# A gated attention and mixture-of-experts block on one core: full expert tiles with copied weights as the stationary operand

**Profiler page.** One profiled execution on the slowest core, in us unless ns is written; L12 is line 12 of the kernel. 1 busy time (PEld: TensorE's weight loads), 2 busy tenths in 40 slices (PEclk: granted clock), 3 DMA queues, 4 the chain that ended last, 5 costly groups with the idle time before them and its releaser, 6 DMA issues.

```text
span 397.9 us, 6563 instructions
## 1 busy us (share of the span) xinstructions
PE 368.6 (93%) x2018; PEld 200.8 (50%) x2018; DVE 228.0 (57%) x819; ACT 216.8 (54%) x422; POOL 132.8 (33%) x114
## 2 busy tenths in 40 slices
PE   8859789989999999999999999999999999999950
PEld 4324478467845688558766433433443343444520
DVE  1899999999998689852737635532553350110100
ACT  3594877585762696353222476656665666432320
POOL 2201121110715332222306456543644363444231
PEclk9988999999999999999999999999999999999996
DMA  7999970184767642368323564344534453446442
GB/s 222 384 387 382 389 260 6 21 235 140 218 102 188 162 79 29 53 147 174 41 41 75 87 108 83 79 75 86 83 79 67 95 80 82 69 91 108 53 51 28
DMA packets 29353, 51.12 MB, mean 128 GB/s; under 512 B 4614, under 2 KB 7942, under 8 KB 29318
## 3 DMA queue, kind: packets, MB, share of 16 engines
q0 software_dynamic: 9920, 22.16, 33.3%
q1 hardware_dynamic: 19110, 28.40, 20.3%
q10 hardware_dynamic: 288, 0.13, 0.1%
HBM read 28.60 MB, written 22.09 MB: 127 GB/s over the span
## 4 chain that ended last, share of the span: by engine, by line
PE 65%; DMA 11%; DVE 9%; ACT 8%; issue 4%; SPq 1%; POOLq 0%; POOL 0%; DVEq 0%; ACTq 0%
PE gate_up L1314 14%; PE down L1349 13%; PE gate_up L1299 12%; DMA out_dram<-y_sb,idx 8%; PE gate_up L1308 8%; PE down L1340 4%; PE turned_x L1281 3%; ACT junk L690 3%; PE front L1262 2%; PE turned_h L1324 2%; DMA xs<-in_x_dram 2%; PE front L1173 1%; ACT x L727 1%; DMA out_dram<-y_sb,tmp 1%; ACT sim L685 1%
## 5 line engine op out<-in xcount | busy, mean ns | idle before, releaser
L1314 PE MATMUL gate_up<-w_gu,xT 128*128 x200 | 90.0, 594 | 0.0
L2042 DVE SCALAR_TENSOR_TENSOR h<-gate_up,p_t,silu 128x256 f32<-128x256 f32 x34 | 16.4, 483 | 113.0 <-ACT silu L761 104.0
L566 POOL DMA_INDIRECT out_dram<-y_sb,idx x25 | 42.4, 1697 | 71.5 <-DMA out_dram<-y_sb,idx 33.6
L1299 PE MATMUL gate_up<-xT,w_shgu 128*128 128x128 f32 x512 | 60.0, 276 | 1.1 <-ACT xT L738 1.1
L1299 PEld LDWEIGHTS gate_up<-xT,w_shgu 128*128 128x128 f32 x512 | 58.6, 192 | 3.6 <-issue 2.3
L545 POOL DMA_INDIRECT xg<-x_rows,idx x34 | 45.2, 1329 | 43.5 <-DMA x_rows<-payl 13.5
L790 ACT ACTIVATE y_sb<-down,gates 128x512 f32<-128x512 f32 x50 | 34.2, 687 | 46.0 <-PE down L1349 31.5
L1314 PEld LDWEIGHTS gate_up<-w_gu,xT 128*128 128x128 f32 x200 | 36.3, 190 | 37.3 <-issue 37.3
L1349 PE MATMUL down<-w_dn,hT 128*128 x100 | 47.3, 597 | 0.9 <-ACT hT L770 0.9
L2025 DVE COPY sim<-w_gu 128x2048 f32 x36 | 41.8, 1222 | 0.9 <-DVE oh_e L1990 0.5
L690 ACT ACTIVATE junk<-sim,probe 128x512 int8<-128x512 f32 x44 | 31.2, 712 | 16.6 <-DVE probe L1723 9.7
(11 more groups left out here) (222 smaller groups left out, 503.3 us busy)
## 6 DMA issues: line engine op xcount, KB each, us to landing
w_gu<-in_L_ffn_gate_up_w_dram SPq DMA_DIRECT2D x8, 1024.0 KB
xs<-in_x_dram SPq DMA_DIRECT2D x4, 1024.0 KB, 6.9
w_dn<-in_L_ffn_down_w_dram SPq DMA_DIRECT2D x8, 512.0 KB
out_dram<-xs SPq DMA_DIRECT2D x4, 1024.0 KB, 6.9
x_rows<-x SPq DMA_DIRECT2D x4, 1024.0 KB, 5.0
out_dram<-y_sb POOLq DMA_DIRECT2D x16, 256.0 KB, 4.5
w_gu<-in_ctx_dram SPq DMA_DIRECT2D x4, 256.0 KB, 5.4
xg<-x_rows,idx POOLq DMA_INDIRECT x34, 4.3
```

The lines of the kernel that those rows point to most:

```text
L566: G.indirect_dma_start(out=out[0:2 * N, :] if t < EARLY else out[:, :], out_offset=bass.IndirectOffsetOnAxis(ap=rows, axis=0), in_=y_at(j) ...
L1299: mm = TE.matmul(g_b[j % 2][:, f * P:(f + 1) * P], w_shgu[:, c, f * P:(f + 1) * P], xT[:, x_slot(j), c], start=(c == 0), stop=(c == DC - 1))
L1314: mm = TE.matmul(g_b[j % 2][:, :], xT[:, x_slot(j), c], w_gu[:, bass.ds(experts[n] * (DC * F2) + c * F2, F2)], start=(c == 0), stop=(c == ...
```

**Starting point.**

| what | value |
|---|---|
| TensorE (PE) busy | 368.6 us, 93% of the span |
| VectorE (DVE) busy | 228.0 us, 57% |
| ScalarE (ACT) busy | 216.8 us, 54% |
| GpSimd (POOL) busy | 132.8 us, 33% |
| PE busy in 225 to 370 us of the span, in four stretches | 35.00 of 35, 40.00 of 40, 40.00 of 40, 30.00 of 30 us |
| PE busy in 370 to 398 us | 13.80 of 28 us |
| DVE copies of expert weights, 128x2048 floats (L2025) | 36, mean 1222 ns |
| POOL scatters (L566) with plain row lists | 25, mean 1697 ns |

**Task.**

```python
def _L0_ffn_ref(hidden_states, router_w, gate_up_w, down_w, shared_gate_w, shared_up_w, shared_down_w):
    B, S, D, I, E, K = (4, 256, 512, 256, 8, 2)
    ...
    shared = jax.nn.silu(x @ shared_gate_w) * (x @ shared_up_w) @ shared_down_w
    logits = x @ router_w
    top_val, top_idx = jax.lax.top_k(logits, K)
    probs = jnp.zeros_like(logits).at[jnp.arange(T)[:, None], top_idx].set(jax.nn.sigmoid(top_val))
    xin = probs.T[:, :, None] * x[None]
    gu = jnp.einsum('etd,edf->etf', xin, gate_up_w)
    gate, up = jnp.split(gu, 2, axis=-1)
    h = jax.nn.silu(gate) * up
    expert_out = jnp.einsum('eti,eid->etd', h, down_w)
    combined = shared + expert_out.sum(axis=0)
    return combined.reshape(Bb, Ss, Dd)
...
x = x + jnp.tanh(g_xattn[0]) * _L0_xattn_ref(ctx_512, _layernorm(x, axis=-1), ...)
x = x + jnp.tanh(g_ffn[0]) * _L0_ffn_ref(_layernorm(x, axis=-1), ...)
```

**Change tried.** From tile 10 on, the 16 full tiles ("staged") go the way of the shared tiles. VectorE copies the expert's gate and up weights into `w_shgu`, whose shared weights are no longer needed by then. It also multiplies the gathered rows by their probabilities before they are turned. `up` then takes 128x128 weight blocks as the stationary operand, the h comes out turned, and `turn_h` with its copy is left out. The mixed tiles move from places 9, 11, ... 25 to 9, 12, 15, 18, 20, ... 28. From job 26 on three output buffers are used in turn instead of two; the order of scatters stays. The lists of the engines are rearranged to match.

```diff
-    MIXED = (9, 11, 13, 15, 17, 19, 21, 23, 25)
+    MIXED = (9, 12, 15, 18, 20, 22, 24, 26, 28)
...
-    Y_FROM = 100
+    Y_FROM = 26
...
+    STAGED = [t for t in range(EARLY + 1, MT) if t not in MIXED]
+    def staged(j):
+        return JOBS[j][0] == "M" and JOBS[j][1] in STAGED
+    def turned(j):
+        return is_m(j) and not staged(j)
...
# TensorE
             def turn_rows(t):
                 if t not in MIXED:
                     load_expert(t)
+                if t in STAGED:
+                    pe.wait_ge(rows_weighed, STAGED.index(t) + 1)
...
-                if kind == "S":
+                if staged(j):
+                    pe.wait_ge(full_staged, STAGED.index(n) + 1)
+                if kind == "S" or staged(j):
                     for f in range(F2 // P):
+                        if f == F2 // P // 2 and folds is not None:
+                            fold(folds)
                         for c in range(DC):
                             mm = TE.matmul(g_b[j % 2][:, f * P:(f + 1) * P], w_shgu[:, c, f * P:(f + 1) * P],
                                            xT[:, x_slot(j), c], start=(c == 0), stop=(c == DC - 1))
...
             def down(j):
                 kind, n = JOBS[j]
-                if kind == "S":
+                if turned(j):
+                    pe.wait_ge(ht_done, turned_count(j) + 1)
+                else:
                     pe.wait_ge(h_ready, j + 1)
-                else:
-                    pe.wait_ge(ht_done, m_count(j) + 1)
...
# VectorE
+            def stage_full(t):
+                k = STAGED.index(t)
+                if k == 0:
+                    dve.wait_ge(exw_in, 2 * 16 * E)
+                dve.wait_ge(gu_ps, (job_of("M", STAGED[k - 1]) if k else job_of("S", B * RT - 1)) + 1)
+                e = dve.value_load(etab[0:1, column_of(t):column_of(t) + 1], min_val=0, max_val=E - 1)
+                V.tensor_copy(w_shgu[:, :, :].rearrange("p c f -> p (c f)"),
+                              w_gu[:, bass.ds(e * (DC * F2), DC * F2)]).then_inc(full_staged, 1)
...
                 V.scalar_tensor_tensor(p_junk[:, r], xg[:, r, D:ROW], 1.0, oh_e[:, column_of(t)],
                                        ALU.mult, ALU.mult, accum_out=p_t[:, r:r + 1]).then_inc(p_ready, 1)
+                if t in STAGED:
+                    dve.wait_ge(p_ready, t + 1)
+                    V.tensor_scalar(xg[:, r, 0:D], xg[:, r, 0:D], p_t[:, r:r + 1], None, ALU.mult).then_inc(rows_weighed, 1)
...
             def gate(j):
                 dve.wait_ge(silu_ready, j + 1)
-                if is_m(j):
+                if turned(j):
...
# the end of TensorE's list
-            up(46)
+            up(46, 44)
             turn_rows(31)
             down(45)
-            turn_h(46)
             up(47)
             turn_rows(32)
             down(46)
-            turn_h(47)
             up(48)
             turn_rows(33)
             down(47)
-            turn_h(48)
             up(49)
             down(48)
-            turn_h(49)
             down(49)
# the end of VectorE's list
             gate(45)
             weight_of(31)
+            stage_full(31)
             gate(46)
             weight_of(32)
+            stage_full(32)
             gate(47)
             weight_of(33)
+            stage_full(33)
             gate(48)
             gate(49)
```

More of the change, by code:

```diff
@@ L91, in is_m, with turned_count @@
         return JOBS[j][0] == "M"
-    def m_count(j):
-        return sum(1 for kind, _ in JOBS[:j] if kind == "M")
+    STAGED = [t for t in range(EARLY + 1, MT) if t not in MIXED]
[3 more added lines that the diff above has]
+        return is_m(j) and not staged(j)
+    def turned_count(j):
+        return sum(1 for k in range(j) if turned(k))
     def x_slot(j):
@@ L354, in flamingo_gated_block @@
         fold_ps = sem("fold_ps")
+        full_staged = sem("full_staged")
+        rows_weighed = sem("rows_weighed")
         folded = sem("folded")
@@ L766, in turned_h @@
             def turned_h(j):
-                act.wait_ge(ht_ps, m_count(j) + 1)
+                act.wait_ge(ht_ps, turned_count(j) + 1)
                 if j >= 2:
@@ L989, in _ @@
             y_of(25)
-            turned_h(26)
             stage_down(1, 0)
@@ L996, in _ @@
             y_of(26)
-            turned_h(27)
             stage_down(1, 2)
@@ L1003, in _ @@
             turned_h(28)
-            stage_down(2, 0)
-            stage_down(2, 1)
-            folded_y(27)
             silu_of(29)
@@ L1009, in _ @@
             y_of(28)
-            turned_h(29)
-            stage_down(2, 2)
-            stage_down(2, 3)
+            stage_down(2, 0)
+            stage_down(2, 1)
+            folded_y(28)
             silu_of(30)
@@ L1015, in _ @@
             y_of(29)
[L1016 to L1019, removed]
+            stage_down(2, 2)
+            stage_down(2, 3)
             silu_of(31)
@@ L1023, in _ @@
             turned_h(31)
-            stage_down(3, 2)
-            stage_down(3, 3)
             silu_of(32)
@@ L1028, in _ @@
             y_of(31)
-            turned_h(32)
-            stage_down(4, 0)
-            stage_down(4, 1)
+            stage_down(3, 0)
+            stage_down(3, 1)
             folded_y(31)
@@ L1035, in _ @@
             y_of(32)
-            turned_h(33)
-            stage_down(4, 2)
-            stage_down(4, 3)
+            stage_down(3, 2)
+            stage_down(3, 3)
             silu_of(34)
@@ L1042, in _ @@
             turned_h(34)
-            stage_down(5, 0)
-            stage_down(5, 1)
-            folded_y(33)
             silu_of(35)
@@ L1048, in _ @@
             y_of(34)
-            turned_h(35)
-            stage_down(5, 2)
-            stage_down(5, 3)
+            stage_down(4, 0)
+            stage_down(4, 1)
+            folded_y(34)
             silu_of(36)
@@ L1055, in _ @@
             turned_h(36)
-            stage_down(6, 0)
-            stage_down(6, 1)
-            folded_y(35)
+            stage_down(4, 2)
+            stage_down(4, 3)
             silu_of(37)
@@ L1061, in _ @@
             y_of(36)
-            turned_h(37)
-            stage_down(6, 2)
-            stage_down(6, 3)
+            stage_down(5, 0)
+            stage_down(5, 1)
+            folded_y(36)
             silu_of(38)
@@ L1068, in _ @@
             turned_h(38)
-            stage_down(7, 0)
-            stage_down(7, 1)
-            folded_y(37)
+            stage_down(5, 2)
+            stage_down(5, 3)
             silu_of(39)
@@ L1074, in _ @@
             y_of(38)
-            turned_h(39)
-            stage_down(7, 2)
-            stage_down(7, 3)
+            stage_down(6, 0)
+            stage_down(6, 1)
+            folded_y(38)
             silu_of(40)
@@ L1081, in _ @@
             turned_h(40)
-            stage_down(8, 0)
-            stage_down(8, 1)
-            folded_y(39)
+            stage_down(6, 2)
+            stage_down(6, 3)
             silu_of(41)
@@ L1087, in _ @@
             y_of(40)
-            turned_h(41)
-            stage_down(8, 2)
-            stage_down(8, 3)
+            stage_down(7, 0)
+            stage_down(7, 1)
+            folded_y(40)
             silu_of(42)
@@ L1094, in _ @@
             turned_h(42)
-            folded_y(41)
+            stage_down(7, 2)
+            stage_down(7, 3)
             silu_of(43)
@@ L1098, in _ @@
             y_of(42)
-            turned_h(43)
+            stage_down(8, 0)
+            stage_down(8, 1)
+            folded_y(42)
             silu_of(44)
@@ L1103, in _ @@
             turned_h(44)
+            stage_down(8, 2)
+            stage_down(8, 3)
             silu_of(45)
@@ L1106, in _ @@
             y_of(44)
-            turned_h(45)
+            folded_y(44)
             silu_of(46)
@@ L1110, in _ @@
             y_of(45)
-            turned_h(46)
             silu_of(47)
@@ L1114, in _ @@
             y_of(46)
-            turned_h(47)
             silu_of(48)
@@ L1118, in _ @@
             y_of(47)
-            turned_h(48)
             silu_of(49)
             y_of(48)
-            turned_h(49)
             y_of(49)
@@ L1320, in turn_h @@
                 pe.wait_ge(h_ready, j + 1)
-                if m_count(j):
-                    pe.wait_ge(ht_done, m_count(j))
+                if turned_count(j):
+                    pe.wait_ge(ht_done, turned_count(j))
                 for c in range(IC):
@@ L1571, in _ @@
             down(25)
-            turn_h(26)
             up(27, 25)
@@ L1575, in _ @@
             down(26)
-            turn_h(27)
             up(28)
@@ L1580, in _ @@
             turn_h(28)
-            up(29, 27)
+            up(29)
             turn_rows(14)
             down(28)
-            turn_h(29)
-            up(30)
+            up(30, 28)
             turn_rows(15)
             down(29)
-            turn_h(30)
-            up(31, 29)
+            up(31)
             turn_rows(16)
@@ L1595, in _ @@
             down(31)
-            turn_h(32)
             up(33, 31)
@@ L1599, in _ @@
```

(89 more changed lines are left out.)

**Predicted.** TensorE was to bound the kernel until the last fold, the scatter chain after it: tile 28's scatter at 359.2 us, five more at 5.60 us, last at 387.2 instead of 389.50, so 2.3 us earlier: 399.3 us, range 396.8 to 402.0.

**After the run.** About level: a run takes 0.31% less time than it did.

The changed kernel took 399.42 us (median of 12 runs, 398.22 to 400.10); the kernel before, over 12 runs beside it, took 400.42 us. The ratio is 0.9969 with a 95% interval of 0.9956 to 0.9982: faster by 0.3%, inside the range and within 0.5%. The profiled execution took 399.27 us, its span is 397.5 us.

A forecast was written before the change was run, and what follows sets the result against it.

The forecast's parts named there:

- TensorE limits until the last fold, and the scatter chain after it: Whole kernel: TensorE busy without a gap until the last mixed tile is folded, then dependent scatters, one each 5.60 us.
- staging saves 0.24 us a tile, 2.9 us in twelve tiles: TensorE before the last fold: a staged tile drops turning h (0.37 us), its `up` takes 3.57 instead of 3.44 us.
- the 359.2 us: Start of tile 28's scatter, behind the last fold: 344.70 + 17.4 (three full tiles later at 5.81 us) - 2.9.
- five scatters remain at 5.60 us each: Tail after tile 28's scatter: five more scatters, not eight, the last starting at 387.2 us instead of 389.50.
- the copy fits between two `up`s: Neighbouring staged tiles: the 1.22 us weight copy should fit while TensorE does a turn and a `down`, some 2.3 us.
- a stall at neighbouring `up`s and longer scatter issues in the tail: Strongest contrary case: copies don't fit and lengthen tail issues; 0.3 us lost per staged tile gives about 404 us; slower: 0.12.

**Why the gain was smaller than predicted.**

The main cause: in the traces staging and the new places make TensorE about 3.2 us faster ahead of the last fold, but VectorE's weight copies for the last three tiles run while GpSimd issues scatters of the chain that ends the kernel. They lengthen three issues from 1.55 us to 2.2 to 2.5 us. The last scatter, forecast to start 2.3 us earlier, started 0.4 us earlier in the trace; the long issues gave back 2.0 us. With only the last three tiles put back to the old way the kernel took 397.86 us, 0.9923 of the kernel before, where the changed kernel is at 0.9969; with three copies that nobody reads put at those scatters it went back to 399.00 us, 0.9956. With the new places and the third buffer but no tile staged it took 400.04 us, 0.9979: staging all 16 tiles added nothing to that beyond the noise, while staging all but the last three did.

- **That TensorE limits until the last fold, and the scatter chain after it, held in the traced executions of the kernels before and after.** The scatter behind the last fold was forecast for 359.2 us and started at 359.16 us, and from there the chain of waits holds only scatters. It doesn't hold always: with the last three tiles put back, the traced execution was led by scatters from 257.89 us on, and with the three copies added to that kernel from 257.07 us on.
- **That staging saves 0.24 us a tile, 2.9 us in twelve tiles, was right in sum and not in its parts.** With no tile staged, but with the new places, TensorE took 139.25 us from the first mixed `up` to the last fold; staged 137.08. So staging gave 2.17 us, 0.18 us a tile, and unevenly: where full and mixed tiles alternate, 0.37 us a tile (13.38 and 13.01 us from fold to fold), but where two full tiles stand between mixed ones and the second one's `up` holds the fold, 0.12 us for both (18.86 and 18.74 us). The prediction had nothing for the new places of the mixed tiles, and these gave 1.0 us. Four of the nine folds, not one, now lie in a full tile's `up`, where one takes 0.86 us and not 1.06; that explains 0.6 us, and the rest stays open. So the 359.2 us was met by errors that nearly cancel.
- **That five scatters remain at 5.60 us each was the step that failed.** They took 6.00 us on the mean, 29.98 us in all. The 5.60 us were measured in a tail in which VectorE copied no weights, and the change puts three copies of 1.23 to 1.47 us into that tail. The last scatter started at 389.14 us, not at 387.2, against 389.50 us in the trace before.
- **That the copy fits between two `up`s failed too, by little.** The room was put at 2.3 us for a copy of 1.22 us. But the 2.3 us still had the turn of h in them (0.22 us there), which a staged tile leaves out: 2.16 us remain. And the copy began only 0.93 us after the `up` before it. In the tail each `up` started 0.14 us after its copy's end, and tiles came 6.02 and 6.20 us apart instead of 5.81. A copy of 1.90 us on ScalarE made TensorE wait 1 us and more, and one of 2.29 us on VectorE as well. Of these stalls nothing reached the end in the changed kernel, since the scatters were later still.
- **The prediction named as a risk both a stall at neighbouring `up`s and longer scatter issues in the tail.** Both happened, and the second counted. The risk was priced at 0.3 us per staged tile over all tiles; what counted was some 0.6 to 0.9 us at each of the three that met a scatter of the tail.
- **The predicted time, 399.3 us, lies beside the measured 399.42 by luck.** It was taken from 401.59 us, the median of three runs; over twelve runs the kernel before took 400.42 us. The gain was put at 2.3 us; the medians make it 1.0 us and the ratio 1.2 us. A starting time that was too high and a gain that was too large cancelled.

How the copy delays the scatter: a scatter's issue keeps GpSimd busy for 1.55 us, and a fast VectorE copy of 128x2048 floats that meets it makes it longer or not by when the two meet. Where the copy was already running when the issue began, the issue ended 1.4 to 1.5 us after the copy did: with 0.55 us of the copy left it took 2.01 us, with 0.97 us left 2.44 us. Where the copy began 0.6 to 1.2 us into the issue, the issue ended some 0.08 us after the copy, at 2.2 to 2.5 us; so it was with the three in the tail. Where the copy began in the first 0.3 us of the issue, the issue took 1.58 to 1.64 us, as at this scatter of the changed kernel ahead of its tail:

```profile
288.62 1.58 POOL L577 DMA_INDIRECT out_dram<-y_sb,idx  x1 [1.81 <-DMA out_dram<-y_sb,idx]
```

```profile
288.76 1.23 DVE L2018 COPY w_shgu<-w_gu 128x2048 f32 x1 [0.32 <-issue]
```

The form counts too. The same copy on ScalarE (1.90 us) met one issue of the tail, and one on VectorE in a form that also sums (2.29 us, about half as fast) met two; these stayed at 1.55 to 1.58 us.

The Trainium skill, page "SBUF — State Buffer", section "Who interferes with whom", says that VectorE's two-port modes, which a copy can use and the form that writes out its accumulator can't, take a pair of ports that GpSimd needs, and that the second to come waits until the first has finished; in "SBUF: two separate sides" it adds that GpSimd then cannot write its DMA descriptors. By that rule, the trace agrees as to which forms delay and as to the copies that began first: with 0.55 us of the copy left when the issue began, the issue grew by 0.46 us. Where the copy began second, the traces differ from the rule: of the three copies in the changed kernel's tail the second and third took 1.29 and 1.47 us, but the first took its usual 1.23 us and wasn't held up at all, and all three issues still ended only after their copies. An issue isn't one undivided hold in these traces.

What stays open: with the last three tiles put back, the traced execution shows issues of 2.2 to 2.6 us in the stretch of mixed tiles too, where VectorE goes on copying weights. In that trace the scatters set the pace there, so these issues may cost time as well; whether the executions that weren't traced are like it isn't shown. What it would bring to keep copies away from them wasn't tried.

**What to carry to other kernels.**

Before moving work to an engine "with room", see what runs beside it on the path that sets the end: a copy on VectorE that costs nothing by its own waits can lengthen the GpSimd DMA issues that it meets, and in a chain of dependent scatters that ends the kernel each such delay goes into the time. A step time read from a tail holds only for what runs in that tail, so price it again when the change adds work there. When the last tiles are bound by another chain, leave an optimization of TensorE out of them: here that was worth another 0.46% (0.9923 against 0.9969).

**What the runs showed of the hardware.**

- A scatter issue on GpSimd took 1.55 to 1.60 us alone. It took 2.0 to 2.6 us where a VectorE copy of 128x2048 floats (1.23 us) had begun 0.1 to 0.7 us before it or began 0.6 to 1.2 us into it, and 1.58 to 1.64 us where the copy began in its first 0.3 us or met only its last 0.22 us.
- A copy on ScalarE (one issue met) and a summing copy on VectorE (two issues met) left the issue at 1.55 to 1.58 us.
- A chain of scatters of 128 rows of 512 floats, each waiting for the one before, goes on in steps of 5.5 to 5.6 us on the mean; issues longer by 0.9, 0.6 and 0.6 us came with steps of 6.29, 6.22 and 6.22 us.
- With 128x128 weight blocks as the stationary operand (32 products of 128 columns) `up` takes 3.57 us, with the rows as the stationary operand (8 products over 512 columns) 3.44 us.
- The same 128x2048 copy took 1.23 us on VectorE in its fast form, 2.29 us in the form that also sums, and 1.90 us on ScalarE.
